# Six PSUM score banks: four for first scores and two for second scores, instead of three and three

## What was changed

First scores get a fourth bank, which is `ps_b`'s third; second scores of the first six units get two banks. From tile 48 (`WIDE_FROM`) second scores go round four banks, as before; the third of these is now free once the last maximum is taken. The conditions for the first use of each bank, and the bank of the matmuls that keep TensorE warm, move along.

```diff
--- before.py
+++ after.py
@@ -49,6 +49,7 @@
 SHIFT_ROWS = 2 * TILES
 OROWS = 32
 BANKS = 3
+A_BANKS, B_BANKS, WIDE_BANKS = 4, 2, 4
 LEAD, GROWTH = 12, 5
 DIRECT = (0,)
 SPREAD_AT, FILL, WARM_STEPS = 9, 3, (1, 4)
@@ -166,15 +167,18 @@
 
         def b_bank(m):
 
-            if m < WIDE_FROM or (m - WIDE_FROM) % (BANKS + 1) < BANKS:
-                return ps_b[:, m % BANKS if m < WIDE_FROM else (m - WIDE_FROM) % (BANKS + 1), :]
-            return ps_a[:, BANKS - 1, :]
+            at = m % B_BANKS if m < WIDE_FROM else (m - WIDE_FROM) % WIDE_BANKS
+            return ps_b[:, at, :] if at < BANKS else ps_a[:, BANKS - 1, :]
 
         def b_bank_free(m):
 
-            if m < WIDE_FROM + BANKS:
-                return exp_done, m - BANKS + 1
-            return (a_reduced, UNITS * TILES) if m == WIDE_FROM + BANKS else (exp_done, m - BANKS)
+            if m < WIDE_FROM + B_BANKS:
+                return exp_done, m - B_BANKS + 1
+            return (a_reduced, UNITS * TILES) if m < WIDE_FROM + WIDE_BANKS else (exp_done, m - WIDE_BANKS + 1)
+
+        def a_bank(n):
+
+            return ps_a[:, n % A_BANKS, :] if n % A_BANKS < BANKS else ps_b[:, BANKS - 1, :]
 
         def place(u):
 
@@ -292,10 +296,12 @@
                     pe.wait_ge(q_filled[half][p], 16)
                     if half == 0:
                         pe.wait_ge(k_filled[p], 16)
-                if n >= BANKS:
-
-                    pe.wait_ge(a_reduced, n - BANKS + 1)
-                pe.matmul(ps_a[:, n % BANKS, :], q_stack[rows, half, g, j // 2, P * t:P * (t + 1)],
+                if n >= A_BANKS:
+
+                    pe.wait_ge(a_reduced, n - A_BANKS + 1)
+                elif n == BANKS:
+                    pe.wait_ge(q_rested, 1)
+                pe.matmul(a_bank(n), q_stack[rows, half, g, j // 2, P * t:P * (t + 1)],
                           k_stack[rows, p, :], start=True, stop=True).then_inc(a_scored, 1)
 
             def score_b(m):
@@ -306,12 +312,12 @@
                 rows = slice(HEAD_ROWS * hh, HEAD_ROWS * (hh + 1))
                 if b == 0:
                     pe.wait_ge(shift_filled[u], 2 if u in DIRECT else 16)
-                if m >= BANKS:
+                if m >= B_BANKS:
 
                     pe.wait_ge(*b_bank_free(m))
                 else:
 
-                    pe.wait_ge(*((k_rested, 1), (k_rested, 2), (q_rested, 1))[m])
+                    pe.wait_ge(*((k_rested, 1), (k_rested, 2))[m])
                 for i in range(2):
                     k0 = P * (2 * kp + i)
                     last = pe.matmul(b_bank(m)[:, HALF * i:HALF * (i + 1)], k_stack[rows, p, k0:k0 + P],
@@ -410,14 +416,14 @@
             for n in range(LEAD):
                 score_a(n)
                 if n == 0:
-                    pe.wait_ge(q_rested, 1)
+                    pe.wait_ge(k_rested, 2)
                 if n < LEAD - 1:
 
-                    keep_warm_in(ps_b[:, BANKS - 1, :], 1 if n else 2)
+                    keep_warm_in(ps_b[:, B_BANKS - 1, :], 1 if n else 2)
                 if n == SPREAD_AT:
                     pe.wait_ge(ident_made, 1)
                     turn_shift(0, (v_kept, 1))
-            keep_warm_in(ps_b[:, BANKS - 1, :], FILL)
+            keep_warm_in(ps_b[:, B_BANKS - 1, :], FILL)
             pe.wait_ge(q_rested, 2)
 
             for m in range(UNITS * TILES):
@@ -642,7 +648,7 @@
                 t, j = divmod(a, J)
                 dve.wait_ge(a_scored, n + 1)
                 at = NT * (j // 2) + t
-                dve.tensor_reduce(neg_max[:, u % 2, j % 2, at:at + 1], ps_a[:, n % BANKS, :], AX.X, ALU.max,
+                dve.tensor_reduce(neg_max[:, u % 2, j % 2, at:at + 1], a_bank(n), AX.X, ALU.max,
                                   negate=True).then_inc(a_reduced, 1)
 
             def keep_shift_rows(u, hh):
```

## The program it belongs to

```python
# x = q: (8, 512, 128); D = 128, 16 heads of 8, scores divided by sqrt(8)
qkv = q @ in_w.T + qkv_bias
qp, kp, vp = jnp.split(qkv, 3, axis=-1)          # to heads
scores = jnp.einsum('bhsd,bhtd->bhst', qh, kh) / scaling
out = jnp.einsum('bhst,bhtd->bhsd', softmax(scores), vh)
x = layernorm(x + out @ out_w.T + out_b)
x = layernorm(x + down(silu(gate(x)) * up(x)))    # hidden 384, integer weights scaled by 1/127
```

## Baseline

| | |
|---|---|
| time, median of 3 (range) | 91.41 us (91.25 to 91.67) |
| profiled execution: its time, span of its slowest core | 91.41 us, 89.9 us |
| spans of the 8 cores | 87.2 to 89.9 us |
| TensorE / VectorE / ScalarE busy | 88% / 65% / 62% |
| 64 maxima on VectorE | 40.1 us, 684 ns each, 3.0 us idle before them |
| 60 exponentials out of `ps_b` | 32.4 us, 601 ns each, 7.4 us idle before them |

### Profiler output for the unedited kernel

One profiled execution on the slowest core, in us unless ns is written; L12 is line 12 of the kernel. 1 busy time (PEld: TensorE's weight loads), 2 busy tenths in 40 slices (PEclk: granted clock), 3 DMA queues, 4 the chain that ended last, 5 costly groups with the idle time before them and its releaser, 6 DMA issues.

```text
span 89.9 us, 2210 instructions; the slowest of 8 cores (87.2 to 89.9 us)
## 1 busy us (share of the span) xinstructions
PE 79.4 (88%) x612; PEld 41.2 (46%) x612; DVE 58.8 (65%) x131; ACT 55.3 (62%) x115; POOL 10.5 (12%) x35
## 2 busy tenths in 40 slices
PE   2998999999999999999999999998999998389800
PEld 1374632233334444554445444463445677378600
DVE  4107969999999799899898997613301175621670
ACT  3327749022259696895968959868999456614610
POOL 6400007710101001010010000104000000030000
PEclk9999999999999999999999999999999999966998
DMA  1967048771002011020110000000000000000022
GB/s 11 299 130 270 21 72 151 142 142 21 7 0 49 15 29 38 1 59 0 29 38 0 2 4 13 0 0 5 0 0 7 0 0 0 0 7 0 0 58 58
DMA packets 4295, 3.78 MB, mean 42 GB/s; under 512 B 572, under 2 KB 3772, under 8 KB 4284
## 3 DMA queue, kind: packets, MB, share of 16 engines
q1 hardware_dynamic: 4140, 3.37, 16.9%
q10 hardware_dynamic: 144, 0.26, 0.8%
HBM read 1.64 MB, written 0.26 MB: 21 GB/s over the span
## 4 chain that ended last, share of the span: by engine, by line
PE 84%; DVE 5%; issue 5%; ACT 2%; DVEq 1%; ACTq 0%
PE ps_a L298 18%; PE ps_o L335 18%; PE ps_b L317 11%; PE ps_b L247 5%; PE ps_b L391 5%; PE ps_a L247 4%; PE ps_m L357 3%; PE ps_b L397 2%; PE ps_o L247 2%; PE ps_b L254 2%; PE ps_a L405 2%; PE ps_a L377 1%; PE ps_a L372 1%; PE ps_a L264 1%; PE ps_m L349 1%
## 5 line engine op out<-in xcount | busy, mean ns | idle before, releaser
L645 DVE TENSOR_REDUCE neg_max<-ps_a 128x1 f32<-128x512 f32 x64 | 40.1, 684 | 3.0 <-PE ps_a L298 2.9
L535 ACT ACTIVATE probs<-ps_b 128x512 f32<-128x512 f32 x60 | 32.4, 601 | 7.4 <-PE ps_b L317 7.2
L298 PE MATMUL ps_a<-k_stack,q_stack 64*128 64x512 bf16 x64 | 21.2, 381 | 0.8
L317 PE MATMUL ps_b<-q_stack,k_stack 64*128 64x256 bf16 x120 | 19.8, 270 | 0.2
L335 PE MATMUL ps_o<-probs,v_ones 128*32 128x256 f32 x256 | 17.1, 384 | 0.0
L298 PEld LDWEIGHTS ps_a<-k_stack,q_stack 64*128 64x128 bf16 x64 | 5.8, 93 | 13.2 <-issue 12.7
L335 PEld LDWEIGHTS ps_o<-probs,v_ones 128*32 128x32 f32 x256 | 7.6, 109 | 4.6 <-issue 2.4
L317 PEld LDWEIGHTS ps_b<-q_stack,k_stack 64*128 64x128 bf16 x120 | 7.3, 94 | 5.1 <-issue 3.4
L567 ACT ACTIVATE silu<-ps_b 128x256 f32<-128x256 f32 x6 | 2.3, 384 | 6.2 <-PE ps_b L391 4.0
L788 POOL CAST max_parts<-neg_max 128x8 bf16<-128x8 f32 x7 | 1.3, 189 | 35.8 <-DVE neg_max L645 35.8
L247 PE MATMUL ps_b<-warm 128*128 128x512 bf16 x15 | 5.3, 387 | 0.0
(11 more groups left out here) (104 smaller groups left out, 87.1 us busy)
## 6 DMA issues: line engine op xcount, KB each, us to landing
q_stack<-q_parts SPq DMA_DIRECT2D x14, 64.0 KB, 2.9
k_stack<-k_parts SPq DMA_DIRECT2D x6, 128.0 KB, 3.5
w_int<-ffn_in SPq DMA_DIRECT2D x1, 576.0 KB, 7.6
pick<-pick_in SPq DMA_DIRECT2D x1, 384.0 KB, 5.8
later<-later_in SPq DMA_DIRECT2D x1, 256.5 KB, 6.1
xT<-xT_in ACTq DMA_DIRECT2D x1, 256.0 KB, 3.4
out<-result SPq DMA_DIRECT2D x2, 128.0 KB, 1.9
first<-first_in SPq DMA_DIRECT2D x1, 129.5 KB, 3.2
```

Of the source, the lines that this page charges most:

```text
L298: pe.matmul(ps_a[:, n % BANKS, :], q_stack[rows, half, g, j // 2, P * t:P * (t + 1)], k_stack[rows, p, :], start=True, stop=True).then_inc ...
L317: last = pe.matmul(b_bank(m)[:, HALF * i:HALF * (i + 1)], k_stack[rows, p, k0:k0 + P], q_stack[rows, half, g, j // 2, :], start=True, stop ...
L535: act.activation(probs[:, u % 2, kp, j, :], b_bank(m), ACT.Exp, scale=SCORE_SCALE).then_inc(exp_done, 1)
L645: dve.tensor_reduce(neg_max[:, u % 2, j % 2, at:at + 1], ps_a[:, n % BANKS, :], AX.X, ALU.max, negate=True).then_inc(a_reduced, 1)
```

## A guess before measuring

The prediction took the loop through TensorE and ScalarE, with two banks for second scores, to bound the kernel: 91.4 + 4.8 (4.3 over five units, about 0.5 in the first) = 96.2 us, range 94.0 to 98.4.

## Timing with the edit

Run time went up by 7.5%.

The kernel with four and two banks takes 98.19 us (median; 97.99 to 98.42) against 91.45 us before: a ratio of 1.0745, 95% interval 1.071 to 1.078. That is 6.7 us slower. The profiled execution took 98.42 us, with a span of 96.9 us on core 1.

A forecast was written before the change was run, and what follows sets the result against it.

The forecast's parts named there:

- The loop: From one unit's second exponential to the next through TensorE and ScalarE: 6.46 us plus about 0.15, so 6.6 against 5.73.
- Second exponential to the fourth score: Start of the chain: the second exponential takes 0.53 us, then the return to TensorE 0.2 (estimate).
- Score to turn: On TensorE, from the fourth second score to the turn of the shift rows: 0.30 us.
- Turn to cast: From TensorE's turn of the shift rows to ScalarE's cast of them: 0.37 us.
- Cast to the fifth exponential: On ScalarE, from the cast of the shift rows to the unit's fifth exponential: 1.38 us.
- End of the seventh exponential to the next unit's first score: Return to TensorE, whose next first score waits for this unit's seventh exponential: 0.2 us.
- Value block to the next second exponential: Last part of the chain, from the second value block to the next unit's second exponential: 1.58 us.
- three exponentials and the late scores of a ring of two: Part of a unit on ScalarE: 1.60 us for three exponentials, about 0.15 for late scores with two banks.
- The loss over five units: In the stage with two kinds of scores: 0.87 us lost a unit, 4.3 us over five units.
- The first unit: First unit of that stage, where exponentials run back to back: about 0.5 us lost.
- The way to the other side: Rival: short handoffs let two banks keep pace, VectorE stays the limit without gaps, 89.2 us; chance of faster 0.05.
- the 2.4 us: VectorE's idle gaps that four first-score banks would cover, some 2.4 us in all; no gain, as VectorE would wait for TensorE.

## Looking back

### Why the prediction held, and what it mis-sized

**The main cause.** The change makes the kernel 6.7 us slower (98.19 against 91.45 us) because second scores have two banks instead of three in the first six units. With only that half of the change, first scores left on three banks, the kernel took 98.2 us and each period, the time from a unit's second exponential to the next unit's, was the same to a hundredth. On a core whose clock stayed up until the last microseconds the cost is 0.6 us in the first unit and 5.7 us in the five periods that follow, and nothing is given back: from there to the end it takes 29.7 us in both kernels. Two of seven later executions of the kernel before took 89.3 and 89.4 us, and against those the cost is 8.8 us.

**The mechanism, as forecast.** The prediction said that a unit's fourth second score must now wait for the unit's second exponential, and that the turn of the shift rows and a value block, which stand behind it in TensorE's queue, would be late with it, while ScalarE waits for that turn. The trace shows just this: the score starts 0.74 us behind the start of the second exponential instead of 0.21, and ScalarE's idle time before the copy of the shift rows is 0.82 us instead of 0.29. With first scores on three banks and the bank that this leaves over given to the fourth second score of each unit, that score no longer waited, the time fell to 95.0 us and 4.1 of the 6.3 us came back on cores that kept their clock. TensorE's queue kept its order: the turn and the value block were ready, and stood behind the waiting score for 0.50 us. The Trainium skill's TensorE: Matmul & The Clock Gate, "Architectural detail", says that this queue can pull weight loads ahead of matmuls in flight. The trace agrees: a value block's sixteen weight loads take 0.62 us from 47.69, its matmuls 1.07 us from 47.72. But the loads of the waiting score itself began at 47.31, 0.03 us before its matmuls, so none ran ahead of that wait.

**The loop, term by term.** The prediction added up a chain of steps from one unit's second exponential to the next unit's, through both engines. The forecast was 6.6 us a unit, and 6.76 was measured. Second exponential to the fourth score: 0.73 forecast, 0.74 measured. Score to turn 0.30, 0.31. Turn to cast (ScalarE's copy of the shift rows) 0.37, 0.37. Cast to the fifth exponential 1.38, 1.41. End of the seventh exponential to the next unit's first score 0.2, 0.14; from there to the value block 0.30, 0.34. Value block to the next second exponential 1.58, 1.58. The term that was too small is the one for three exponentials and the late scores of a ring of two: 1.60 and 0.15 us forecast, but 1.87 measured (fifth exponential at 49.43, end of the seventh at 51.30), since the seventh exponential waited 0.18 us for its score, and the score for the fifth exponential.

**What was mis-sized.** The loss over five units was put at 4.3 us and is 5.7. The larger part, 0.8 us, is that the period is 6.76 us and not 6.6, mostly by the term above. Another 0.5 us lies in the period before: I took 5.73 us, one unit's, for all five, but they sum up to 28.16 us, as the first is only 5.35. After the change the first period is shorter than the others too, 6.60 us, and the last is longer, 6.98: ScalarE's copy of the turned rows (0.39 us) falls into it, which cost nothing before while VectorE set the pace and now lies in the loop through ScalarE. The first unit was put at 0.5 us and is 0.6. That makes 6.3 us instead of 4.8. The remaining 0.4 us of the 6.7 is of the size by which the slowest cores differ otherwise: in the two profiled executions, whose spans differ by 7.0 us, the slowest core after the change started its first exponential 0.4 us later than the slowest core before, and its fall of the clock cost 0.2 us more. So 98.19 us lies near the upper end of the range, 94.0 to 98.4, and not at 96.2; that it lies inside owes something to the width of the range. The way to the other side, in which two banks keep pace and VectorE loses its gaps, was put at 89.2 us, but 91.4 less 2.4 is 89.0; no run came near it.

**VectorE's gaps.** The prediction held that the 2.4 us that a fourth bank of first scores might save would be no gain, since VectorE would wait for TensorE in the loop. Its idle time before the maxima rose from 3.0 to 9.7 us (7.8 us on a core that kept its clock), and with three banks for first scores beside two for second scores the time was the same as with four beside two. The Trainium skill's Perfetto Trace Analysis, "Optimization Strategy", says that a gap which recurs on the engine that should be saturated can mean too few PSUM buffers. Here VectorE had such a gap before, 0.28 to 0.35 us in the units of the steady stretch, but adding the bank where the gap was, out of the ring next to it, made the gap 0.82 us. Whether a fourth bank for first scores alone would close it no run shows.

**The clock.** The prediction left it out, which cost little: luck, as a fall before the change stood against a fall after it. TensorE's granted clock fell to 0.50, 1.2 GHz instead of 2.4, on some cores in the first unit, behind a wait of 0.66 us for an exponential, and cost the slowest core 1.9 us there. Before, the slowest cores paid 1.7 us for a fall near the end. With one warming matmul ahead of each first score through the first unit that fall disappeared and the time only went from 98.2 to 97.8 us, as some cores met a late one. So pauses and the clock that falls behind them are not the main cost: if they were, the time would have dropped below 94 us.

**A better order that brought nothing.** With the turn and the value block put ahead of the waiting fourth score in TensorE's queue the period fell from 6.76 to 6.42 us, as the loop says, but the time was 98.8 us instead of the 95.5 to 97 that were expected. Cores without a fall of the clock were 92.0 to 92.4 us instead of 93.4, five of eight met one or two falls and were 95.2 to 96.8. Why it falls more often in that order stays open.

### What to carry to other kernels

A bank is worth what its ring is waited for, and in an in-order queue a wait holds back everything behind it: before taking a buffer from a ring, list what stands in the producer's queue behind the first instruction that will wait, and close the loop through it. A gap of 0.3 us on the pacing engine doesn't show that its neighbour, with 0.8 us gaps and seemingly spare buffers, can give one up. Take a period from several units of the stage, not from one, and compare cores whose clock stayed up.

### What the hardware showed unexpectedly

On core 1 TensorE's clock fell to half at 28 us though from 12 us on the engine had never been idle for longer than 0.66 us; it was busy 0.39 us in the microsecond from 26 to 27 and 0.95 us in the next. It stayed at the lower level for about seven microseconds (28.0 to 34.8 us). Core 6 had the same pause of 0.66 us, at 24.92, and no fall there. The late falls came behind a longer pause of 1.51 us (core 0, before 83.12 us; the fall at 84.3), and core 6 had that one too (1.52 us, to 82.83), but no fall until 90.6. So the pauses alone don't tell which core falls, and what else does stays open. Equal programs on eight cores fell at different places, some in the first unit, some near the end, some in both, so the slowest core mostly pays for one fall, and removing one place moved the time by 0.4 us only.
